# Short attention over 192 keys, with the last 64 keys of a head pair in one block-diagonal tile

**Profile.** One profiled execution on the slowest core, in us unless ns is written; L12 is line 12 of the kernel. 1 busy time (PEld: TensorE's weight loads), 2 busy tenths in 40 slices (PEclk: granted clock), 3 DMA queues, 4 the chain that ended last, 5 costly groups with the idle time before them and its releaser, 6 DMA issues.

```text
span 2172.0 us, 30447 instructions
## 1 busy us (share of the span) xinstructions
PE 2062.6 (95%) x11782; PEld 1833.1 (84%) x11782; DVE 1011.9 (47%) x2255; ACT 730.3 (34%) x1768; POOL 487.7 (22%) x533
## 2 busy tenths in 40 slices
PE   3699999999975999999999999999999999999997
PEld 3688888888854998999889989988988998988996
DVE  4677887788657534224322433342233353234221
ACT  3557656675622323113211321231123132123110
POOL 1354645555441111100110110110011111011100
PEclk9899999999996999999999999999999999999999
DMA  5112211221024424203310431250134134124111
GB/s 140 59 33 84 83 51 49 66 83 51 18 70 138 112 48 135 60 12 96 108 29 14 127 88 14 67 147 16 14 87 127 29 108 119 16 65 111 29 15 16
DMA packets 95533, 148.39 MB, mean 68 GB/s; under 512 B 7920, under 2 KB 49312, under 8 KB 95376
## 3 DMA queue, kind: packets, MB, share of 16 engines
q1 hardware_dynamic: 79632, 109.36, 15.6%
q0 software_dynamic: 15744, 36.71, 9.3%
HBM read 110.66 MB, written 35.39 MB: 67 GB/s over the span
## 4 chain that ended last, share of the span: by engine, by line
PE 67%; DVE 1%; issue 1%; POOL 0%; POOLq 0%; ACT 0%; DVEq 0%
PE psH L1559 32%; PE psY L1559 32%; PE psX L1573 1%; PE psI L1615 1%; DVE w_lo L1040 0%; PE psI L1605 0%; POOL out_dram L1375 0%; POOLq L1297 0%; DVE moves L1433 0%; DVE onehot L1441 0%; DVE psH L1511 0%; DVE hT_lo L1537 0%; DVE ys L1481 0%; DVE ys L1066 0%; DVE eq_t L1424 0%
## 5 line engine op out<-in xcount | busy, mean ns | idle before, releaser
L1537 DVE SCALAR_TENSOR_TENSOR hT_lo<-psH,hT_hi 128x384 fp32r<-128x384 f32 (+1 forms) x384 | 209.8, 546 | 932.7 <-ACT hT_hi L1400 932.7
L1400 ACT ACTIVATE hT_hi<-psH 128x384 fp32r<-128x384 f32 (+1 forms) x384 | 185.2, 482 | 1120.2 <-PE psH L1559 1120.2
L1559 PE MATMUL psH<-xgT_hi,w_hi 128*128 128x384 f32 (+2 forms) x1536 | 484.8, 316 | 4.6 <-issue 4.2
L1559 PE MATMUL psH<-xgT_hi,w_lo 128*128 128x384 f32 (+2 forms) x1536 | 484.3, 315 | 1.9 <-issue 1.9
L1559 PE MATMUL psH<-xgT_lo,w_hi 128*128 128x384 f32 (+2 forms) x1536 | 482.8, 314 | 3.4 <-issue 3.4
L1559 PE MATMUL psY<-w_hi,hT_hi 128*128 128x512 f32 (+1 forms) x1002 | 403.7, 403 | 0.9 <-issue 0.8
L1559 PE MATMUL psY<-w_hi,hT_lo 128*128 128x512 f32 (+1 forms) x1002 | 394.5, 394 | 0.0
L1559 PE MATMUL psY<-w_lo,hT_hi 128*128 128x512 f32 (+1 forms) x1002 | 394.3, 393 | 0.0
L1559 PEld LDWEIGHTS psH<-xgT_hi,w_hi 128*128 128x128 f32 x1536 | 290.6, 189 | 30.3 <-issue 13.8
L1559 PEld LDWEIGHTS psH<-xgT_lo,w_hi 128*128 128x128 f32 x1536 | 290.8, 189 | 15.2
L1559 PEld LDWEIGHTS psH<-xgT_hi,w_lo 128*128 128x128 f32 x1536 | 290.6, 189 | 3.5 <-issue 3.5
(11 more groups left out here) (186 smaller groups left out, 2877.0 us busy)
## 6 DMA issues: line engine op xcount, KB each, us to landing
stage<-in_L_ffn_W_dram SPq DMA_DIRECT2D x128, 512.0 KB, 4.5
x_sb<-in_x_dram SPq DMA_DIRECT2D x8, 896.0 KB, 5.6
x_res<-in_x_dram SPq DMA_DIRECT2D x8, 896.0 KB, 5.4
out_dram<-x_res SPq DMA_DIRECT2D x8, 896.0 KB, 4.8
xn_rows<-xn SPq DMA_DIRECT2D x8, 896.0 KB, 4.8
c_sb<-in_ctx_dram SPq DMA_DIRECT2D x16, 375.0 KB
out_dram<-zrow SPq DMA_DIRECT2D x9, 256.0 KB, 4.1
xg<-xn_rows,gid POOLq DMA_INDIRECT x72, 3.6
```

The costliest lines, as they stand in the source:

```text
L1400: nc.scalar.activation(hT[0][:, f % 2, 0:m], psH[f % 2][:, 0:m], ACT.Relu).then_inc(h_hi, 1)
L1537: nc.vector.scalar_tensor_tensor(out=hT[1][:, f % 2, 0:m], in0=psH[f % 2][:, 0:m], scalar=0.0, in1=f32(hT[0][:, f % 2, 0:m]), op0=ALU.max, ...
L1559: mm = nc.tensor.matmul(out, stationary(a, c), moving(b, c), start=first and c == chunks[0] and j == 0, stop=last and c == chunks[-1] and ...
```

**Timings so far.**

| what | value |
|---|---|
| time, median of 3 runs | 2175.95 us (2173.24 to 2176.39) |
| profiled execution: span | 2172.0 us |
| TensorE matmul busy, whole span | 2062.6 us (95%) |
| VectorE / ScalarE / GpSimd busy, whole span | 1011.9 / 730.3 / 487.7 us |
| first and last transpose of probabilities start at | 61.5 / 624.6 us |
| mean granted TensorE clock | 0.981 |

**Task.**

```python
# 16 batches, 224 queries of width 512, 750 keys of width 384, 8 heads of 64
def xattn(x, context, mask, W_q, W_k, W_v, W_o, b_o):
    q = (x @ W_q).reshape(b, n, 8, 64)
    k = (context @ W_k).reshape(b, j, 8, 64)
    v = (context @ W_v).reshape(b, j, 8, 64)
    sim = einsum('bihd,bjhd->bhij', q, k) * 64 ** -0.5
    sim = where(mask[:, None, None, :], sim, max_neg)
    attn = softmax(sim)
    return einsum('bhij,bjhd->bihd', attn, v).reshape(b, n, 512) @ W_o + b_o

# mask = not (key < len), len = 750 - randint(0, 188): at most the last 187 keys take part
x = x + xattn(layernorm(x), ctx, mask, ...)
x = x + ffn(layernorm(x), Wr, W1, W2)   # 8 experts, top 2, capacity 1120, relu, width 2048
```

**Modification.** The short path takes the last 192 keys (128 + 64) where it took 250 (two tiles of 125). For a pair of heads, the probabilities of both are laid side by side, so that their two groups of 64 last keys form one tile of 128. One transpose and one product serve that tile for both heads; its values are kept in a block-diagonal tile `vb`, zero outside the blocks. The even unit of a head pair transposes and multiplies its 128 first keys alone, the odd one its own and the shared tile. For that, the keys of the second head are stored in another order, the last 64 keys of both batches are loaded twice in two arrangements, and the probabilities get four buffers for head pairs instead of four for units. The step lists are as they were.

```diff
@@ -32,7 +32,8 @@
 KC = 125
-NKEY = 2 * KC
+KA, KB = 128, 64
+NKEY = KA + KB
...
@@ -121,10 +122,25 @@
     sp.dma_start(T["x_sb"][:], x.rearrange("o r t d -> (o r) t d")).then_inc(T["x_in"], 16)
+    c = A["ctx"].rearrange("(q b) k d -> q b k d", b=2)[bass.ds(p, 1)]
+    sp.dma_start(T["c_sb"][:, 0:3:2, :], c[:, :, SK - NKEY:SK - KB, :].rearrange("o b k d -> (o k) b d")).then_inc(T["c_in"], 16)
     for b in range(2):
-        c = A["ctx"].rearrange("(q b) (c r) d -> q b r c d", b=2, r=KC)[bass.ds(p, 1)]
-        sp.dma_start(T["c_sb"][:, 2 * b:2 * b + 2, :],
-                     c[:, b, :, SK // KC - 2:SK // KC, :].rearrange("o r c d -> (o r) c d")).then_inc(T["c_in"], 16)
+        rest = c[:, b, SK - KB:SK, :].rearrange("o k d -> (o k) d")
+        sp.dma_start(T["c_sb"][b * KB:(b + 1) * KB, 1, :], rest).then_inc(T["c_in"], 16)
+        sp.dma_start(T["c_sb"][(1 - b) * KB:(2 - b) * KB, 3, :], rest).then_inc(T["c_in"], 16)
+
+
+C_LOADS = 5 * 16
+
+
+def mask_order(half):
+
+    return slice(half * KA, half * KA + NKEY)
+
+
+def keys_a(half):
+
+    return slice(half * 2 * KA, half * 2 * KA + KA)
...
@@ -272,19 +288,20 @@
         x_sb, c_sb, x_in, c_in = T["x_sb"], T["c_sb"], T["x_in"], T["c_in"]
-        m_sb, mb = sb("m_sb", [R, 2, NKEY], U8), sb("mask_bias", [R, 2, NKEY])
+        m_sb, mb = sb("m_sb", [R, 2, NKEY], U8), sb("mask_bias", [R, 2, NKEY + KA])
...
         xT = [sb(f"xT_{k}", [128, DCH, TP * R], F32R) for k in ("hi", "lo")]
-        cT = [sb(f"cT_{k}", [128, CCH, TP * KC], F32R) for k in ("hi", "lo")]
+        cT = [sb(f"cT_{k}", [128, CCH, TP * 128], F32R) for k in ("hi", "lo")]
...
         qz = [[sb(f"q{h}_{k}", [128, 2, TP * R], F32R) for k in ("hi", "lo")] for h in range(2)]
-        kz = [sb(f"k{h}", [128, 2, TP * KC], F32R) for h in range(2)]
+        kz = [sb(f"k{h}", [128, 2, 2 * NKEY], F32R) for h in range(2)]
...
-        v_sb = [sb(f"v_{k}", [KC, TP, HP, 192], F32R) for k in ("hi", "lo")]
-        P = sb("probs", [R, 4, 2, NKEY])
-        pT = [sb(f"pT_{k}", [KC, 2, 2 * S], F32R) for k in ("hi", "lo")]
+        va = [sb(f"va_{k}", [KA, 2, HP, 192], F32R) for k in ("hi", "lo")]
+        vb = [sb(f"vb_{k}", [128, HP, 2, 2, DH], F32R) for k in ("hi", "lo")]
+        P = sb("probs", [R, 4, 2, 2 * NKEY])
+        pT = [sb(f"pT_{k}", [128, 2, 2 * S], F32R) for k in ("hi", "lo")]
...
@@ -337,7 +354,16 @@
-            return src[0:KC, 0:D].rearrange("p (a h d) -> p a h d", h=2, d=DH)[:, :, h, :]
+            return src[:, 0:D].rearrange("p (a h d) -> p a h d", h=2, d=DH)[:, :, h, :]
+
+        def rest_half(src, b):
+
+            return src[b * KB:(b + 1) * KB, 0:HP * DH].rearrange("p (a d) -> p a d", d=DH)
+
+        def rest_home(of, i, half):
+
+            h = i - 1
+            return of[half * KB:(half + 1) * KB, :, half ^ h, h, :]
...
@@ -346,6 +372,30 @@
             return (i % NU) // 4, (i // 2) % 2, i % 2
+
+        def first_k(src, piece):
+
+            if piece:
+                return src[:, KA:KA + 2 * KB].rearrange("p (b k) -> p b k", k=KB)
+            return src.rearrange("p (b k) -> p b k", k=KA)[:, 0:3:2, :]
+
+        def second_k(of, piece):
+
+            if piece:
+                return of.rearrange("p (b k) -> p b k", k=KB)[:, 0:6:5, :]
+            return of[:, KB:KB + 2 * KA].rearrange("p (b k) -> p b k", k=KA)
+
+        def half(i):
+
+            return (i ^ i // 2) % 2
+
+        def probs(i):
+
+            return P[:, i // 2 % 4, :, half(i) * NKEY:(half(i) + 1) * NKEY]
+
+        def turned_cols(i):
+
+            return 2 * S if i % 2 else S
...
@@ -412,7 +462,7 @@
                         pool.wait_ge(recip, NU * p + i + 1)
-                        nc.gpsimd.tensor_tensor(P[:, i % 4], P[:, i % 4], rsum[:, i % 4, :].unsqueeze(2).to_broadcast([R, 2, NKEY]),
+                        nc.gpsimd.tensor_tensor(probs(i), probs(i), rsum[:, i % 4, :].unsqueeze(2).to_broadcast([R, 2, NKEY]),
...
@@ -442,10 +494,13 @@
                 elif kind == "fc":
-                    nc.scalar.activation(cT[0][:, i, :], src[:, 0:TP * KC], ACT.Copy).then_inc(proj_hi, 1)
+                    nc.scalar.activation(cT[0][:, i, :], src[:, 0:TP * 128], ACT.Copy).then_inc(proj_hi, 1)
+                elif kind == "v" and i in (0, 3):
+                    nc.scalar.activation(va[0][:, i // 3, :, 0:64], v_half(src, 0), ACT.Copy)
+                    nc.scalar.activation(va[0][:, i // 3, :, 128:192], v_half(src, 1), ACT.Copy).then_inc(proj_hi, 1)
                 elif kind == "v":
-                    nc.scalar.activation(v_sb[0][:, i, :, 0:64], v_half(src, 0), ACT.Copy)
-                    nc.scalar.activation(v_sb[0][:, i, :, 128:192], v_half(src, 1), ACT.Copy).then_inc(proj_hi, 1)
+                    nc.scalar.activation(rest_home(vb[0], i, 0), rest_half(src, 0), ACT.Copy)
+                    nc.scalar.activation(rest_home(vb[0], i, 1), rest_half(src, 1), ACT.Copy).then_inc(proj_hi, 1)
...
@@ -453,8 +508,9 @@
                 else:
-                    for h in range(2):
-                        a = nc.scalar.activation(kz[h][own[h], i % 2, :], src[own[h], 0:TP * KC], ACT.Copy)
+                    nc.scalar.activation(kz[0][own[0], i % 2, :], src[own[0], 0:2 * NKEY], ACT.Copy)
+                    for piece in range(2):
+                        a = nc.scalar.activation(second_k(kz[1][own[1], i % 2, :], piece), first_k(src[own[1], 0:2 * NKEY], piece), ACT.Copy)
...
@@ -469,13 +525,14 @@
                         for it in range(2):
-                            e = nc.scalar.activation(P[:, i % 4, it, :], P[:, i % 4, it, :], ACT.Exp,
+                            e = nc.scalar.activation(probs(i)[:, it, :], probs(i)[:, it, :], ACT.Exp,
...
                         act.wait_ge(t_mm, NU * p + i + 1)
-                        nc.scalar.activation(pT[0][:, i % 2, :], psT[i % 2][0:KC, 0:2 * S], ACT.Copy).then_inc(pt_hi, 1)
+                        n = turned_cols(i)
+                        nc.scalar.activation(pT[0][:, i % 2, 0:n], psT[i % 2][:, 0:n], ACT.Copy).then_inc(pt_hi, 1)
...
@@ -505,17 +562,22 @@
                 elif kind == "fc":
-                    a, h, o = src[:, 0:TP * KC], cT[0][:, i, :], cT[1][:, i, :]
+                    a, h, o = src[:, 0:TP * 128], cT[0][:, i, :], cT[1][:, i, :]
+                elif kind == "v" and i in (0, 3):
+                    nc.vector.tensor_tensor(va[1][:, i // 3, :, 0:64], v_half(src, 0), f32(va[0][:, i // 3, :, 0:64]), ALU.subtract)
+                    a, h, o = v_half(src, 1), va[0][:, i // 3, :, 128:192], va[1][:, i // 3, :, 128:192]
                 elif kind == "v":
-                    nc.vector.tensor_tensor(v_sb[1][:, i, :, 0:64], v_half(src, 0), f32(v_sb[0][:, i, :, 0:64]), ALU.subtract)
-                    a, h, o = v_half(src, 1), v_sb[0][:, i, :, 128:192], v_sb[1][:, i, :, 128:192]
+                    nc.vector.tensor_tensor(rest_home(vb[1], i, 0), rest_half(src, 0), f32(rest_home(vb[0], i, 0)), ALU.subtract)
+                    a, h, o = rest_half(src, 1), rest_home(vb[0], i, 1), rest_home(vb[1], i, 1)
...
-                    nc.vector.tensor_tensor(kz[0][64:128, i % 2, :], src[0:64, 0:TP * KC], f32(kz[0][0:64, i % 2, :]), ALU.subtract)
-                    a, h, o = src[64:128, 0:TP * KC], kz[1][64:128, i % 2, :], kz[1][0:64, i % 2, :]
+                    nc.vector.tensor_tensor(kz[0][64:128, i % 2, :], src[0:64, 0:2 * NKEY], f32(kz[0][0:64, i % 2, :]), ALU.subtract)
+                    moved = [first_k(src[64:128, 0:2 * NKEY], 0), second_k(kz[1][64:128, i % 2, :], 0), second_k(kz[1][0:64, i % 2, :], 0)]
+                    nc.vector.tensor_tensor(moved[2], moved[0], f32(moved[1]), ALU.subtract)
+                    a, h, o = first_k(src[64:128, 0:2 * NKEY], 1), second_k(kz[1][64:128, i % 2, :], 1), second_k(kz[1][0:64, i % 2, :], 1)
...
@@ -541,8 +603,9 @@
                 dve.wait_ge(m_in, 32 * n)
-                nc.vector.tensor_scalar(mb[:], m_sb[:], 1.0, BIG, ALU.subtract, ALU.mult).then_inc(mbias, 1)
-                dve.wait_ge(mbias, n)
+                nc.vector.tensor_scalar(mb[:, :, 0:NKEY], m_sb[:], 1.0, BIG, ALU.subtract, ALU.mult).then_inc(mbias, 1)
+                nc.vector.tensor_scalar(mb[:, :, NKEY:], m_sb[:, :, 0:KA], 1.0, BIG, ALU.subtract, ALU.mult).then_inc(mbias, 1)
+                dve.wait_ge(mbias, 2 * n)
...
@@ -574,12 +637,13 @@
                             s = nc.vector.tensor_tensor_reduce(
-                                out=P[:, i % 4, it, :], in0=psS[i % 2][0:R, it * NKEY:(it + 1) * NKEY], in1=mb[:, b, :],
+                                out=probs(i)[:, it, :], in0=psS[i % 2][0:R, it * NKEY:(it + 1) * NKEY], in1=mb[:, b, mask_order(half(i))],
...
                         dve.wait_ge(pt_hi, NU * p + i + 1)
-                        nc.vector.tensor_tensor(pT[1][:, i % 2, :], psT[i % 2][0:KC, 0:2 * S], f32(pT[0][:, i % 2, :]),
+                        n = turned_cols(i)
+                        nc.vector.tensor_tensor(pT[1][:, i % 2, 0:n], psT[i % 2][:, 0:n], f32(pT[0][:, i % 2, 0:n]),
...
```

(48 more changed lines are left out.)

**Predicted.** TensorE was taken to bound the attention: 9 to 10 us less per pair, 72 to 79 us over 8 pairs, less some 12 us for new waits and the first pair, gave 2110 us, range 2094 to 2132.

**After the run.** New time over old: 0.9731, so faster.

The changed kernel takes 2115.9 us (median of 4 runs, 2113.85 to 2119.57) against 2175.97 us before. The ratio is 0.9731 with a 95% interval of 0.9719 to 0.9743, a gain of 60.1 us. It lies in the forecast range, 5.9 us above the forecast of 2110.

A forecast was written before the change was run, and what follows sets the result against it.

The forecast's parts named there:

- TensorE bounds the attention: Attention, 240 to 320 us: TensorE busy 80.00 of 80 us, VectorE 65.49, so what leaves TensorE leaves the end.
- The length of a pair: Attention: a pair of batches takes about 66 us, said to equal its matmuls added up by start distances.
- The sum of what leaves TensorE: Attention matmuls and transposes: 9 to 10 us less per pair, 72 to 79 us over 8 pairs.
- Scores: 64 score matmuls per pair lose 58 of 250 columns: 1.6 us by proportion, perhaps half of that.
- Output: Attention output: 24 of 96 matmuls per pair go, at 0.11 us start distance, 2.6 us.
- transposes: Transposes of probabilities: 16 of 64 per pair go, at 0.107 us start distance, 1.7 us.
- the key projection: 36 key projection matmuls per pair lose 116 of 500 columns, by proportion 1.9 us.
- the value projection: 18 of 36 value projection matmuls per pair lose half of 512 columns, 2.0 us.
- The new waits: TensorE waits 1 to 2 us more per pair, mostly for the probabilities' low half and the score bank.
- The first pair: First pair of batches in the attention: already waits for others, so gives less; with new waits some 12 us off.
- the experts stay as they are: Experts, after the attention: no change expected from this edit.
- The way to the other side: Attention: short matmuls don't shorten, VectorE sets the pace, pair stays 66 us, time 2180 us; within 0.2% 0.02, slower 0.02.

**Why the prediction was right, and where its steps were off.**

**The main cause.** The kernel became 60.1 us faster because TensorE, which sets the pace of the steady pairs of batches, lost 9.2 us of matmul time per pair, while new waits for VectorE took back 1.1 us. A steady pair went from 71.0 to 63.0 us. With matmuls repeated until TensorE had about its old work, and the other engines left light, the steady pair went back to 69.9 us and the kernel to 2154.98 us. The 20 us by which that stays under the kernel before (2175.06 us beside it) are repeats that cost less than what was removed (about 7 us), the start and the end of the attention (9 us), and the experts (4 us in the traces). With split work put back on ScalarE and VectorE instead (their busy time rose by 1.8 and 2.4 us per pair), the pair took 63.4 us and the kernel 2118.07 us. Of the 60 us the shared block-diagonal tile gives about 22: with only the TensorE work that it saves put back, the kernel took 2138.07 us.

**That TensorE bounds the attention** was right. It was read from a stretch in which TensorE was busy 80.00 of 80 us, and the experiments confirm it for the steady pairs.

**The length of a pair** was wrong: said to be about 66 us, it was 71.0. It had been worked out by counting one kind of matmul in a window of 80 us that holds no whole number of pairs (78 score matmuls between 240 and 320 us, 64 to a pair, give 65.6 us; the 80 us before give 75). The start distances do not add up to 66 us either: with the distances inside runs of like matmuls the 448 matmuls of a pair come to 70.2 us. The first of a run can take more, as at 252.55 us before, where the next output matmul starts 0.21 us later and those that follow 0.11 us. The error did no harm, as the forecast went by differences.

**The sum of what leaves TensorE** was 9 to 10 us per pair by forecast and 9.2 by measurement, but its terms erred both ways, and that they cancelled was luck. Scores, shortened from 250 to 192 columns, gave 0.92 us where 1.6 by proportion was the forecast, with half of it as the doubt that was named: the start distance fell from 0.116 to about 0.098 us, less than in proportion. Output gave 2.3 (2.6 forecast), transposes 2.3 (1.7), the key projection 1.8 (1.9), the value projection 2.06 (2.0). The transposes gave more because those that stayed follow each other faster too, 0.095 instead of 0.109 us.

**The new waits** had the right size, 1 to 2 us per pair forecast and 1.1 measured, and the wrong names. They were expected for the low half of the probabilities and for the score bank. In the steady pairs neither appears. TensorE waits 0.73 us per pair for the low half of the values in the shared tile, which the list of VectorE puts behind layer norm work, and 0.38 us for the key split in three operations. The fear that a denser VectorE would pace the kernel was too large: with 2.4 us more of its busy time per pair, and 1.8 us more of ScalarE's, the pair grew by 0.4 us. VectorE's own work fell by 4.2 us per steady pair, where 4 us had been the estimate.

**The first pair** was said to give less; how little was not worked out. Together with the waits it was to cost some 12 us of an ideal 72 to 79. The ideal by measured distances is 8 x 9.2 = 73 us, and 60 arrived: six pairs of waits take 6 to 7 us, and the first pair lacks 9.0 us, of which the 2.1 us that it starts earlier make up a part. Between its first scores and the transposes of the normalised input it took 57.8 us against 58.0: TensorE was busy 37.2 us there instead of 41.4, and idle 20.6 instead of 16.6, as the engines wait for each other in turn. The change made one such wait new: TensorE stood 3.83 us for the third value tile, needed one unit after the first output where before that output followed without a wait, and went on at half clock. With that tile's split moved ahead of a weight chunk on ScalarE and VectorE, the wait was 2.77 us and the stretch 55.8 us, in one trace; the kernel's time, 2114.88 us, cannot be told from 2115.9.

**That the experts stay as they are** was right for their code and not quite for their time: in the two profiled executions the part behind the attention took 1522.8 us before and 1528.4 after. It varied from 1518.4 to 1529.4 us over all traces, longer where more of it ran at half clock, and a cause in the change is not shown.

**The way to the other side**, a VectorE that sets the pace so that nothing is gained, did not come about: with split work put back until VectorE was 87% busy, the kernel still took 2118.07 us.

**What to carry to other kernels.**

Where one engine is busy without a gap, count what a change takes from its stream by start distances, kind by kind; that sum, less about a tenth for new waits, held here in the steady pairs; over the whole kernel 60 of 73 us arrived. Take the length of a loop body from two marks of an operation that comes once per iteration, never from counts in a window. When the bounding engine gets faster under fixed step lists, look for the waits at values that an operand split now delivers later than it is wanted, and expect little where the engines take turns.

**What the hardware did that was not expected.**

In one run with more TensorE work the first pair was shorter. With matmuls repeated in the value and key projections, scores, transposes and outputs, the wait for the third value tile was 1.14 instead of 3.83 us, and the clock did not fall behind it. TensorE in that run, in the same value projection:

```profile
68.31 0.40 PE L712 MATMUL psJ<-w_hi,cT_hi 128*128 128x512 f32 x1
68.55 0.40 PE L712 MATMUL psJ<-w_lo,cT_hi 128*128 128x512 f32 x1
68.78 0.39 PE L712 MATMUL psJ<-w_hi,cT_lo 128*128 128x512 f32 x1
```

The granted clock of that run is 1.00 between 67 and 72 us, where the changed kernel has 0.50 after its longer wait, so 2.4 against 1.2 GHz. The nine matmuls of 512 columns took 2.06 us (68.31 to 70.37) against 3.87 us (68.15 to 72.02), and the stretch from the first scores (44.57 us) to the normalised input (100.42 us) took 55.9 us with more matmuls, against 57.8 us with fewer. More work alone does not do it: with only the transposes and output matmuls of the even units repeated, the wait was 3.04 us, the clock 0.50 between 67 and 72 us, and the stretch 57.8 us. What an idle TensorE cost here is its wait and the slow matmuls behind it.

By start distances at full clock, split-precision matmuls took 0.23 us for 512 columns, 0.173 us for 384, 0.11 us for 224 and 0.098 us for 192; at half clock 512 columns took 0.43 us. The Trainium skill, "TensorE: Matmul & The Clock Gate", section "Wait — 56ns, not 53.3ns?", gives a start distance of N ÷ 1.2 GHz at the low clock and N ÷ 2.4 GHz plus about 2.5 ns at the high one. At the low clock the trace agrees (0.43 us measured, 0.427 by the page); at the high one it lies above (0.231 against 0.216 us for 512 columns, 0.098 against 0.083 us for 192), so here the constant part is some 13 to 19 ns, and the measured distances were used.
